# Landing waits in place of memsets between GpSimd's gathers

## The edit

The memsets go. Where they stood between the position gathers, GpSimd now waits before the first gather of a group until the group before has landed. In the return it waits before each quarter until the quarter before has landed; before, it waited only ahead of the fourth quarter, for the first. Layer 2's loop has one step more and in its last two steps waits for PE instead of spreading queries, and pool_rest4 moves from behind all position gathers to before the last eight.

```diff
--- before.py
+++ after.py
@@ -87,7 +87,6 @@
         bq16 = sb("bq16", [128, 1], f16)
         bq = sb("bq", [128, 1])
         sel_b = sb("sel_b", [128, NC])
-        pause = sb("pause", [128, 128])
         ps = ctx.enter_context(nc.psum_tensor("ps", [128, 8 * 512], f32))
 
         def bank(n, w=512):
@@ -384,17 +383,15 @@
                     pool.indirect_dma_start(out=xg16[:, i % RX, h, :, :].rearrange("p r n -> p (r n)"), out_offset=None, in_=xrows_d,
                                             in_offset=bass.IndirectOffsetOnAxis(ap=gidx[:, g:g + 1], axis=0)).then_inc(s_xg[i % RX], 16)
             for v in range(EARLY, IN_L0):
-                if v % 2 == 0:
-                    pool_pause(pool, link)
+                if v > EARLY and v % VG == 0:
+                    pool_landed(pool, v // VG - 1)
                 pool_gather(pool, v)
             for k in range(RY):
                 pool.wait_ge(s_ys[k], 16 * len(range(k, NT, RY)))
             for c in range(NCH):
-                if c == 3:
-                    pool.wait_ge(s_xg[0], returned(0))
+                if c:
+                    pool.wait_ge(s_xg[(c - 1) % 3], returned(c - 1))
                 for b in range(c * BC, (c + 1) * BC):
-                    if b and b % 2 == 0:
-                        pool_pause(pool, link)
                     for j in range(PICKS):
                         at = j * B + b
                         pool.indirect_dma_start(out=y2[:, b, j, :], out_offset=None, in_=y_d,
@@ -1168,19 +1165,21 @@
         def pool_layer2(pool, link):
             pool_queries(pool, 0)
             for v in range(IN_L0, IN_L0 + 8):
-                if v % 2 == 0:
-                    pool_pause(pool, link)
+                if v % VG == 0:
+                    pool_landed(pool, v // VG - 1)
                 pool_gather(pool, v)
             pool.wait_ge(R0["dve_step"], DVE_ROWS + 2 * NCH)
             pool_queries(pool, 1)
             pool_queries(pool, 2)
             for v in range(IN_L0 + 8, IN_L1):
-                if v % 2 == 0:
-                    pool_pause(pool, link)
+                if v % VG == 0:
+                    pool_landed(pool, v // VG - 1)
                 pool_gather(pool, v)
-            for b in range(1, B):
+            for b in range(1, B + 1):
                 if b + 2 < B:
                     pool_queries(pool, b + 2)
+                else:
+                    pool.wait_ge(A2["st"], 2 * (b + 2 - QS) + 2)
                 for v in range(IN_L1 + PER_STEP * (b - 1), IN_L1 + PER_STEP * b):
                     if v >= KEYS_AT and (v - KEYS_AT) % VG == 0 and v < 64:
                         pool.wait_ge(A2["s"], 2 * ((v - KEYS_AT) // VG) + 2)
@@ -1189,9 +1188,11 @@
                     pool_gather(pool, v)
                 if b in KEYS_IN:
                     pool_keys(pool, POOL_KEYS[KEYS_IN.index(b)])
-            for v in range(IN_L1 + PER_STEP * (B - 1), S):
-                if v % 2 == 0:
-                    pool_pause(pool, link)
+            for v in range(IN_L1 + PER_STEP * B, S):
+                if v % VG == 0:
+                    pool_landed(pool, v // VG - 1)
+                if v == REST_AT:
+                    pool_rest4(pool)
                 pool_gather(pool, v)
 
         def act_queries(act, c):
@@ -1511,6 +1512,7 @@
         PER_STEP = 3
         IN_L0 = EARLY + 12
         IN_L1 = IN_L0 + 12
+        REST_AT = S - 2 * VG
         qhalf = big[:, 0:QR * NH2 // 2 * S].rearrange("p (r n) -> p r n", r=QR)
 
         def pool_gather(pool, v):
@@ -1520,8 +1522,8 @@
             pool.indirect_dma_start(out=pe[:, v * D:(v + 1) * D], out_offset=None, in_=ins["rpe"],
                                     in_offset=bass.IndirectOffsetOnAxis(ap=idx[:, v:v + 1], axis=0)).then_inc(s_pos[g % 2], 16)
 
-        def pool_pause(pool, link):
-            link(pool.memset(pause[:], 0.0))
+        def pool_landed(pool, g):
+            pool.wait_ge(s_pos[g % 2], 16 * VG * (g // 2 + 1))
 
         def pool_layer4(pool, link):
             pool.wait_ge(M0["w16"], E)
@@ -2671,8 +2673,6 @@
                 pool_layer4(pool, link)
             if stop > 2:
                 pool_layer2(pool, link)
-            if stop > 4:
-                pool_rest4(pool)
             if stop > 5:
                 pool_layer5(pool, link)
             if stop > 6:
```

## What the kernel has to compute

```python
# layer 0: two of eight experts for each token, weighted
scores_topk, idx_topk = jax.lax.top_k(logits, K)
weights = jax.nn.softmax(scores_topk, axis=-1)
...
out = jnp.einsum('bsed,bse->bsd', y, combine)
...
# layer 4: one row of rpe for each pair (v, m), hops is 128 x 128 indices
pos_emb = rpe[hops]
pe = pos_emb.reshape(Sq, Sq, NH, DH)
k_hop = jnp.einsum('bhvc,vmhc->bhvm', qh, pe)
qk = jnp.einsum('bhsd,bhtd->bhst', qh, k_scaled)
C = (qk + k_hop) * D
```

## Where the time went without the edit

| what | value |
|---|---|
| time, median of 3 runs | 746.96 us (746.91 to 748.87) |
| the profiled execution | 748.38 us, span 746.5 us |
| PE busy | 651.8 us (87%) |
| VectorE busy | 570.2 us (76%) |
| ScalarE busy | 526.1 us (70%) |
| GpSimd (POOL) busy | 335.2 us (45%) |
| gathers of positions (L1520) | 128, 134.4 us, mean 1050 ns |
| gathers of the return (L400) | 32, 30.6 us, mean 958 ns |
| memsets between gathers (L1524) | 40, 9.4 us, mean 235 ns |
| chain that ended last, by engine | PE 49%, DVE 18%, POOL 12%, ACT 12%, issue 5%, DMA 3% |

### Profiler output for the unedited kernel

One profiled execution on the slowest core, in us unless ns is written; L12 is line 12 of the kernel. 1 busy time (PEld: TensorE's weight loads), 2 busy tenths in 40 slices (PEclk: granted clock), 3 DMA queues, 4 the chain that ended last, 5 costly groups with the idle time before them and its releaser, 6 DMA issues.

```text
span 746.5 us, 13805 instructions
## 1 busy us (share of the span) xinstructions
PE 651.8 (87%) x5039; PEld 447.9 (60%) x5039; DVE 570.2 (76%) x1117; ACT 526.1 (70%) x1078; POOL 335.2 (45%) x345
## 2 busy tenths in 40 slices
PE   5278999588898998998999999989999998888967
PEld 5157887233554554555995666547878776666622
DVE  5869996887899857998665888589982346667777
ACT  4775762566886764677538775759885689999877
POOL 4776675777777778889000000179950040000000
PEclk8589999899999999999899999999999999999988
DMA  8526582111111114410000000800000000000001
GB/s 304 177 56 182 132 136 72 51 46 40 33 35 36 34 52 74 68 40 9 1 1 1 1 0 2 285 0 2 1 1 1 1 1 1 1 0 1 1 0 57
DMA packets 40274, 36.12 MB, mean 48 GB/s; under 512 B 21800, under 2 KB 30256, under 8 KB 40208
## 3 DMA queue, kind: packets, MB, share of 16 engines
q1 hardware_dynamic: 33616, 21.73, 10.1%
q0 software_dynamic: 6592, 13.51, 8.0%
HBM read 30.11 MB, written 5.11 MB: 47 GB/s over the span
## 4 chain that ended last, share of the span: by engine, by line
PE 49%; DVE 18%; POOL 12%; ACT 12%; issue 5%; DMA 3%; SPq 0%; ACTq 0%; DVEq 0%; POOLq 0%
PE ps L1354 5%; PE ps L1594 4%; PE ps L1631 3%; POOL pe L2005 3%; POOL pe L400 3%; PE ps L2373 3%; POOL pe L2013 3%; PE ps L1622 3%; PE ps L1002 3%; PE ps L213 3%; ACT big L2429 2%; PE ps L1612 2%; PE ps L1539 2%; PE ps L1031 2%; PE ps L2339 2%
## 5 line engine op out<-in xcount | busy, mean ns | idle before, releaser
L1520 POOL DMA_INDIRECT pe<-in_rpe,idx x128 | 134.4, 1050 | 35.7 <-issue 24.8
L384 POOL DMA_INDIRECT pe<-normed_rows,pe x46 | 48.2, 1048 | 20.2 <-issue 10.4
L1996 POOL TENSOR_SCALAR big<-big,wcols 128x256 f32<-128x256 f32 x1 | 0.9, 922 | 121.0 <-DMA big<-in_l3f_w 121.0
L525 ACT ACTIVATE pe<-ps,wcols 128x256 f32<-128x256 f32 x92 | 38.5, 476 | 21.9 <-PE ps L432 21.9
L1737 ACT ACTIVATE big<-ps,small 128x128 f32<-128x128 f32 x128 | 34.7, 383 | 17.5 <-PE ps L1622 17.5
L1354 PE MATMUL ps<-nT,big 128*128 128x512 f16 x192 | 44.4, 379 | 0.0
L1212 ACT ACTIVATE big<-ps 128x1024 f32<-128x1024 f32 x32 | 32.6, 1019 | 15.4 <-PE ps L999 15.3
L2373 PEld LDWEIGHTS ps<-big,pe 128*128 128x128 f32 x288 | 34.3, 192 | 11.9 <-ACT big L2421 5.9
L432 PE MATMUL ps<-big 128*128 128x256 f16 x276 | 35.4, 280 | 5.8 <-DVE big L578 4.5
L1232 DVE TENSOR_REDUCE small<-ps 128x16 f32<-128x1024 f32 x32 | 38.2, 1217 | 1.0 <-PE ps L993 1.0
L2373 PE MATMUL ps<-big,pe 128*128 128x128 f32 x288 | 35.5, 277 | 1.8 <-ACT big L2421 1.8
(11 more groups left out here) (432 smaller groups left out, 1981.7 us busy)
## 6 DMA issues: line engine op xcount, KB each, us to landing
pe<-in_l2f_w SPq DMA_DIRECT2D x16, 256.0 KB, 6.5
tile_results<-big SPq DMA_DIRECT2D x23, 128.0 KB
pe<-in_xrow SPq DMA_DIRECT2D x4, 512.0 KB, 5.2
big<-in_l0x_w SPq DMA_DIRECT2D x8, 256.0 KB, 7.0
pe<-in_rpe,idx POOLq DMA_INDIRECT x128
cT<-in_cT SPq DMA_DIRECT2D x2, 512.0 KB, 4.5
nT<-in_l0x_w SPq DMA_DIRECT2D x4, 256.0 KB, 8.0
vx<-in_l0x_w SPq DMA_DIRECT2D x4, 256.0 KB, 9.3
```

The costliest lines, as they stand in the source:

```text
L384: pool.indirect_dma_start(out=xg16[:, i % RX, h, :, :].rearrange("p r n -> p (r n)"), out_offset=None, in_=xrows_d, in_offset=bass.Indirec ...
L525: ins_ = act.activation(hid32[:, i % RF, f, :], hidden_ps(i, u)[:, f % 2, :], ACT.Relu, bias=wcols[:, bass.ds(at + (COL_AT["l0x_b1"][0] + ...
L1520: pool.indirect_dma_start(out=pe[:, v * D:(v + 1) * D], out_offset=None, in_=ins["rpe"], in_offset=bass.IndirectOffsetOnAxis(ap=idx[:, v:v ...
```

## A guess before measuring

GpSimd, issuing the return's 32 gathers, was taken as the bound: the fourth quarter lands 3.7 us later, 0.8 us hidden, so all behind starts about 2.9 us later. Forecast 749.9 us, range 748.2 to 752.2.

## Measured

New time over old: 1.0049, so close to no change.

| what | value |
|---|---|
| changed kernel, median of 27 runs | 753.02 us (748.4 to 755.6) |
| kernel before, median of 27 runs beside them | 748.53 us (746.91 to 755.35) |
| ratio after / before | 1.0049, 95% interval 1.0034 to 1.0064 |
| span of the profiled execution, before and after | 746.5 and 750.9 us |
| GpSimd busy, before and after | 335.2 and 325.2 us |

The change makes the kernel slower by about half a per cent. The ratio times the 746.96 us known before is 750.6 us, within the range that was given and 0.7 us from the forecast. The median of 753.02 us itself lies above the range, because the kernel before also measured higher beside it than the 746.96 us known when the forecast was made.

The account below looks back on a forecast made before the run.

Parts of the forecast that it names:

- The waits as a cost on the chain: Layer 0's return: three quarter ends cost 1.5 us each, four removed memsets give back 0.19 us each; fourth quarter lands 3.7 us later.
- The restart after a landing: GpSimd at the return's quarter ends: estimated 0.5 us, so the next quarter's first gather starts 2.96 us behind instead of 1.44.
- Hidden time behind VectorE: Fourth quarter of the return: VectorE works on the third until 165.64, hiding 0.8 us of the delay.
- The position gathers before the return end early enough: Ahead of the return: position gathers end in time for the last tile results, landed at 121.0, so they add nothing.
- the forecast of 2.9 us: VectorE's work on the return's fourth quarter starts about 2.9 us later, and all behind it follows.
- The rest should stay off the path: Outside the return: nothing added; last position rows land at 365 to 373 us, before PE's last turn at 377.7.
- The way to the other side: Restart as short as 0.3 us, VectorE freed in layers 3 and 4: 748.0 us, no real change; within 0.3% given 0.27.

## Review

### Why the prediction was right, and where it was not

**The main cause.** The change puts waits for the landing of earlier gathers where short memsets of an unread tile stood. The return of layer 0's results is a stretch in which one engine, GpSimd, issues 32 gathers one behind another, and everything after it depends on the last of them. A landing wait makes GpSimd idle while the last gather is in flight. The three waits between the quarters of the return held GpSimd for 1.81, 1.75 and 1.90 us. From the first gather to the last the return grew from 40.62 to 43.42 us, with the four other memsets gone; the work behind it started 4.0 us later, and nothing of that was given back. With four further landing waits in the return, the kernel went from 1.0049 to 1.0162 of the kernel before. With memsets back in place of the landing waits in the return, ahead of it and among the last forty position gathers, it measured 0.9989 (0.9967 to 1.001). With them back among the last forty alone, and the return's waits kept, it stayed at 1.0052 (1.0026 to 1.0078).

One thing speaks against a simple sum: with the return's memsets put back alone the kernel still took 1.0050 (1.0033 to 1.0067), and with those of the gathers ahead of it too 1.0039. The waits in the return and ahead of it are enough for the loss, but taking them out isn't enough to be rid of it; the waits among the last forty gathers, below, are the other part.

**The waits as a cost on the chain: right.** The prediction said that each quarter end would cost 1.5 us and each memset removed within a quarter would give back 0.19 us, so that the last quarter lands 3.7 us later. The return itself grew by 2.8 us. The restart after a landing was mis-sized: 0.5 us was assumed from a restart of 0.71 us behind the stores, and the rows show 0.26 us. From the last gather of a quarter to the first of the next it is 2.75, 2.70 and 2.84 us, not 2.96, which makes 0.6 us. The rest is that the return before was longer than its spacing of 1.25 and 1.44 us adds up to (24 x 1.25 + 7 x 1.44 = 40.1 us against 40.62), since single gathers took up to 1.09 us and single memsets 0.34 us.

**Hidden time behind VectorE: right.** The prediction took 0.8 us of the last quarter's delay as hidden behind VectorE's earlier work. The last gather starts 4.6 us later and VectorE's work on it 169.52 - 165.56 = 4.0 us later: 0.7 us was hidden.

**"The position gathers before the return end early enough": wrong.** They were off the path before because GpSimd had 5.04 us to spare before the tile results came. But a landing can take much longer there than in the return: the first one awaited took 6.6 us from the start of its gather and held GpSimd for 5.96 us, the next 2.6 us, and held it for 1.78 us. This was beside the row gathers and stores of the experts' tiles, which kept the DMA engines busy in 0.65 of the stretch from 60 to 117 us. The return started at 123.56 instead of 121.73. These 1.8 us are missing from the sum; with them the 4.0 us of the profiled run come out (1.8 + 2.8 - 0.7 = 3.9).

Not all of them are the waits' doing. The last tile result was sent off 1.0 us later than in the trace before, as it also was in two of the three experiments' traces without these waits (119.75 and 119.95 instead of 118.68; 118.99 in the third). Counted from there, the waits held the return back for 0.8 to 1.3 us in the changed kernel's trace and for at most 0.5 us in the three other traces that have them. The step that failed was to price a landing by the 2.46 us of an idle stretch of DMA. In the sum, this miss and the oversized restart had opposite signs, and the forecast of 2.9 us came near for that reason too; the ratio of 1.0049 stands for 3.7 us.

**"The rest should stay off the path": not safely, and the larger lesson.** The last of the position rows that GpSimd gathers for layer 4 must have landed when PE (TensorE) turns, that is transposes, them. The prediction put their landing at 365 to 373 us. In the profiled run of the changed kernel they landed at about 377.3, and PE turned them at 379.05 without idle time: off the path, but by 1.8 us. Two things made them later than forecast. The extra step of layer 2's loop brought a wait for layer 2's matmuls, which the prediction doesn't count: the last 43 position gathers started at 280.11 instead of 270.45, and at 276.49 even where the return was as before. And from there to the last gather it took 94.7 to 95.8 us in the five traces with landing waits among the last forty, GpSimd's share in the spread of layer 4's queries, 15.3 to 15.9 us, included, and 84.4 us in the two with memsets.

This second chain hangs on the end of layer 2, so it doesn't run beside the return but moves with it: its start was 3.0 us sooner with the return put back and 4.9 us later with seven waits in the return. What it runs beside is PE's own way through layers 3 and 4. PE stood idle for 1.03 to 1.65 us before this last turn in four traces, and one of them is the kernel with seven waits, whose return ended last of all. In these four, four matmuls at the start of layer 4 took 1.95 or 1.96 us; in the four traces without idle time they took 3.1 to 3.6 us, at a lower granted clock. So the rows are late where PE happens to be quick there, whether the return is early or late.

What the second chain is worth isn't settled. With memsets back in the return and among the gathers ahead of it, the kernel took 1.0039 (1.0026 to 1.0052), and with memsets in place of the landing waits among the last forty gathers too 0.9989 (0.9967 to 1.001), which is 3.7 us, where the two traces differ by 1.3 us. With the return's waits kept, the same replacement brought nothing (1.0049 and 1.0052). The two losses don't add up, and no trace shows why.

**A wait is paid after the instruction has "ended".** GpSimd's rows give 0.94 us for a gather, and its landing comes 2.4 to 2.6 us after its start, in the chain's rows. The Trainium skill's page Perfetto Trace Analysis, section "DMA Instruction — SWDGE (GPSIMD)", says that such a row ends when descriptors have been generated and not when the data has moved. By that, the trace agrees: 132.30 + 0.94 is the end of the row, 134.79 the landing.

**The way to the other side: not seen.** It supposed a shorter restart and VectorE freed by the missing memsets. The restart was indeed 0.26 us, but VectorE gave nothing back: with only the moved spread, the extra loop step and the first landing waits of layer 2 left of the change, the kernel was the same as before within its interval; no gain from them was found.

### What to carry to other kernels

Where one engine issues a run of DMAs on the critical path, a wait for landing inside the run costs the flight time and the restart less the usual distance between two issues, here 1.3 to 1.6 us each, and it reached the end; a short filler instruction between them costs 0.19 us. A flight time taken from a quiet stretch can't be used for one in which the DMA engines are busy (2.5 us against 6.6 us for the worst here). When undoing the suspected part brings nothing back, test it together with the others before the suspicion is dropped, and look for idle time of the engine where two chains meet. And before such a chain is called parallel, look at what its first instruction waits for: here it hung on the suspected part itself.

### What the runs showed of the hardware

The granted TensorE clock falls at places that differ between executions of nearly the same program, and this moves a span by 1 to 2 us in this kernel. At the start of layer 4, PE stands idle for 1.1 us and then runs four matmuls of 128x512. In the changed kernel and in the one with seven waits, PE's timeline shows for them:

```profile
349.69 3.26 PE L212 MATMUL ps<-xT,consts 128*128 128x512 f32 x4 [1.13 <-DVE xT L1472]
```

```profile
354.63 1.96 PE L212 MATMUL ps<-xT,consts 128*128 128x512 f32 x4 [1.14 <-DVE xT L1474]
```

The same four matmuls took 3.63 us in the kernel before. Over the 4 us from their start the granted clock was 0.57 of full speed before and in the changed kernel and 1.00 with seven waits, means of stretches at the two levels of 1.2 and 2.4 GHz. In the kernel with memsets back among the last forty gathers alone, a fall of this kind came in layer 2: 32 matmuls on the chain took 1.84 us there instead of 1.00, and layer 3 began 1.7 us later than the return's delay explains (4.15 against 2.48 us). A difference of 2 us between two spans therefore says little here; the times of events within a stage, and many runs for the ratio, say more.

Gathers of the position rows, whose rows on GpSimd last 0.94 us as a rule, took up to 2.7 us beside layers 3 and 4 in the changed kernel and once 4.8 us in each of the two kernels with memsets back among the last forty gathers, and the spread of eight operations took 11.4 to 15.9 us depending on when it ran. What holds them up was not tested.
